# GroupNorm, 3x3 convolution and residual on one core: x moved by half image instead of by channel half of a half image

### What does this kernel compute?

```python
def reference(x, L0_conv_weight):          # x (32, 256, 64, 64) f32, weight (256, 256, 3, 3) f32
    return x + _L0_conv_ref(_gn(x), L0_conv_weight)

def _gn(v, G=32, eps=1e-5):                # mean and variance over 8 channels of one image
    g = v.reshape(B_, G, C_ // G, H_, W_)
    m = jnp.mean(g, axis=(2, 3, 4), keepdims=True)
    s = jnp.var(g, axis=(2, 3, 4), keepdims=True)
    return ((g - m) / jnp.sqrt(s + eps)).reshape(v.shape)
# _L0_conv_ref: 3x3 convolution, stride 1, padding 1, computed by FFT in the reference
```

### Which lines change?

The views of x and out have the channel half behind the partition, one transfer takes both channel halves of a half image, and there is one semaphore for each half image and direction where there were two. A store waits for the second channel half's `x_done`. ScalarE sums image 0 in the order h, c where it had c, h.

```diff
--- before.py
+++ after.py
@@ -35,8 +35,8 @@
     PAIR_BANKS = (((0, 1), (2, 3)), ((4, 5), (0, 1)))
     END_BANKS = ((2, 3), (4, 5))
 
-    x_v = x.rearrange("n (c p) (h r) w -> n h c p (r w)", p=P, h=2)
-    out_v = out.rearrange("n (c p) (h r) w -> n h c p (r w)", p=P, h=2)
+    x_v = x.rearrange("n (c p) (h r) w -> n h p c (r w)", p=P, h=2)
+    out_v = out.rearrange("n (c p) (h r) w -> n h p c (r w)", p=P, h=2)
     w_v = weight.rearrange("(c p) i a b -> c p (i a b)", p=P)
 
     with ExitStack() as ctx:
@@ -101,8 +101,8 @@
         prod = ctx.enter_context(nc.psum_tensor("prod", [P, 8, NPIX], f32))
 
         w_loaded = [sem(f"w_loaded{c}") for c in range(CH)]
-        x_loaded = [[sem(f"x_loaded{h}{c}") for c in range(CH)] for h in range(2)]
-        stored = [[sem(f"stored{h}{c}") for c in range(CH)] for h in range(2)]
+        x_loaded = [sem(f"x_loaded{h}") for h in range(2)]
+        stored = [sem(f"stored{h}") for h in range(2)]
         const_step = sem("const_step")
         const_ready = sem("const_ready")
         wscale_step = sem("wscale_step")
@@ -183,38 +183,34 @@
 
         @block.sync
         def _(sp):
-            def load(i, par, h, c):
-                sp.dma_start(xbuf[:, par, h, c, :], x_v[i, h, c]).then_inc(x_loaded[h][c], 16)
+            def load(i, par, h):
+                sp.dma_start(xbuf[:, par, h], x_v[i, h]).then_inc(x_loaded[h], 16)
 
             def image(i, par, more):
                 for h in range(2):
-                    for c in range(CH):
-                        sp.wait_ge(x_done, 4 * i + 2 * h + c + 1)
-                        sp.dma_start(out_v[i, h, c], xbuf[:, par, h, c, :]).then_inc(stored[h][c], 16)
-                    for c in range(CH if more else 0):
-                        wait_all(sp, (stored[h][c], 16 * i + 16), (x_loaded[h][c], 16 * i + 32))
-                        load(i + 2, par, h, c)
+                    sp.wait_ge(x_done, 4 * i + 2 * h + 2)
+                    sp.dma_start(out_v[i, h], xbuf[:, par, h]).then_inc(stored[h], 16)
+                    if more:
+                        wait_all(sp, (stored[h], 16 * i + 16), (x_loaded[h], 16 * i + 32))
+                        load(i + 2, par, h)
 
             for c in range(CH):
                 sp.dma_start(wraw[c], w_v[c]).then_inc(w_loaded[c], 16)
-            for c in range(CH):
-                for h in range(2):
-                    load(0, 0, h, c)
+            for h in range(2):
+                load(0, 0, h)
             for h in range(2):
                 if h == 1:
                     for l in range(2):
                         sp.wait_ge(inner_added[l], 16)
-                for c in range(CH):
-                    sp.wait_ge(x_loaded[h][c], 16)
-                    load(1, 1, h, c)
+                sp.wait_ge(x_loaded[h], 16)
+                load(1, 1, h)
             with sp.Fori(0, IMAGES // 2 - 1) as two:
                 image(2 * two, 0, True)
                 image(2 * two + 1, 1, True)
             image(LAST - 1, 0, False)
             image(LAST, 1, False)
             for h in range(2):
-                for c in range(CH):
-                    sp.wait_ge(stored[h][c], 16 * IMAGES)
+                sp.wait_ge(stored[h], 16 * IMAGES)
 
         @block.gpsimd
         def _(pool):
@@ -259,8 +255,8 @@
         def _(act):
             def add_up(i, par, h, c):
 
-                before = 2 * c + h if isinstance(i, int) and i == 0 else 4 * i + 2 * h + c
-                wait_all(act, (x_loaded[h][c], 16 * (i + 1)), (squares_ready, CH * i), (sums_ready, before))
+                before = 4 * i + 2 * h + c
+                wait_all(act, (x_loaded[h], 16 * (i + 1)), (squares_ready, CH * i), (sums_ready, before))
                 nc.scalar.activation(xbuf[:, par, h, c, :], xbuf[:, par, h, c, :], ACT.Copy,
                                      accum_out=sums[:, CH * h + c:CH * h + c + 1]).then_inc(sums_ready, 1)
 
@@ -423,8 +419,8 @@
             act.wait_ge(table_ready, 1)
             act.wait_ge(wrec_ready, 1)
             nc.scalar.activation(wraw[0], wraw[0], ACT.Copy, scale=wrec[:, 0:1]).then_inc(w_scaled_act, 1)
-            for c in range(CH):
-                for h in range(2):
+            for h in range(2):
+                for c in range(CH):
                     add_up(0, 0, h, c)
             square_up(0, 0, 0)
             square_up(0, 0, 1)
```

### Where does the old version spend its time?

One profiled execution on the slowest core, in us unless ns is written; L12 is line 12 of the kernel. 1 busy time (PEld: TensorE's weight loads), 2 busy tenths in 40 slices (PEclk: granted clock), 3 DMA queues, 4 the chain that ended last, 5 costly groups with the idle time before them and its releaser, 6 DMA issues.

```text
span 2724.4 us, 39264 instructions
## 1 busy us (share of the span) xinstructions
PE 2677.9 (98%) x15420; PEld 1515.2 (56%) x15420; DVE 2553.4 (94%) x2740; ACT 2132.1 (78%) x1875; POOL 225.6 (8%) x272
## 2 busy tenths in 40 slices
PE   5999999999999999999999999999999999999999
PEld 3555555555555555555555555555555555555555
DVE  8899999999999999999999999999999999999997
ACT  7887787777777877877778778778777787787773
POOL 1100000000000000000000000000000000000000
PEclk8999999999999999999999999999999999999999
DMA  5775665665665756756756657667567566576653
GB/s 154 155 176 137 151 172 126 159 172 115 172 162 123 177 141 144 175 125 156 174 115 172 165 120 177 144 141 173 129 155 173 115 171 167 119 177 147 138 116 93
DMA packets 75056, 406.98 MB, mean 149 GB/s; under 512 B 8304, under 2 KB 8816, under 8 KB 41968
## 3 DMA queue, kind: packets, MB, share of 16 engines
q0 software_dynamic: 37840, 135.55, 37.4%
q1 hardware_dynamic: 37152, 270.81, 26.4%
HBM read 136.58 MB, written 134.22 MB: 99 GB/s over the span
## 4 chain that ended last, share of the span: by engine, by line
PE 95%; ACT 1%; DVE 0%; issue 0%; DVEq 0%; ACTq 0%
PE prod L497 71%; PE prod L510 24%; ACT xn L286 0%; ACT xn L270 0%; ACT v_hi L307 0%; DVE xbuf L783 0%; DVE xbuf L775 0%; DVE sumdiff L731 0%; DVE item L650 0%; DVE item L646 0%; DVE diff L711 0%; ACT v_lo L303 0%; ACT first L314 0%; DVE sumdiff L730 0%; DVEq L42 0%
## 5 line engine op out<-in xcount | busy, mean ns | idle before, releaser
L497 PE MATMUL prod<-v_hi,u_hi 128*128 128x504 f16 (+1 forms) x3072 | 1166.8, 380 | 7.3 <-DVE v_lo L678 4.1
L497 PE MATMUL prod<-v_lo,u_hi 128*128 128x504 f16 (+1 forms) x3072 | 1166.8, 380 | 0.0
L497 PE MATMUL prod<-v_hi,u_lo 128*128 128x504 f16 (+1 forms) x3072 | 1166.8, 380 | 0.0
L303 ACT ACTIVATE v_lo<-item 128x2048 f16<-128x2048 f32 x255 | 486.8, 1909 | 311.7 <-DVE item L653 188.1
L510 PE MATMUL prod<-v_hi,ue_hi 128*128 128x256 f16 x2048 | 559.0, 273 | 6.1 <-issue 2.7
L510 PE MATMUL prod<-v_hi,ue_lo 128*128 128x256 f16 x2048 | 558.9, 273 | 0.0
L510 PE MATMUL prod<-v_lo,ue_hi 128*128 128x256 f16 x2048 | 558.8, 273 | 0.0
L497 PEld LDWEIGHTS prod<-v_hi,u_hi 128*128 128x128 f16 x3072 | 301.1, 98 | 364.5 <-issue 7.9
L497 PEld LDWEIGHTS prod<-v_hi,u_lo 128*128 128x128 f16 x3072 | 301.1, 98 | 363.2 <-issue 0.7
L497 PEld LDWEIGHTS prod<-v_lo,u_hi 128*128 128x128 f16 x3072 | 301.1, 98 | 356.0 <-issue 0.6
L307 ACT ACTIVATE v_hi<-item 128x2048 f16<-128x2048 f32 x255 | 484.0, 1898 | 0.0
(11 more groups left out here) (117 smaller groups left out, 2331.2 us busy)
## 6 DMA issues: line engine op xcount, KB each, us to landing
xbuf<-in_x_dram SPq DMA_DIRECT2D x128, 1024.0 KB, 6.6
out_dram<-xbuf SPq DMA_DIRECT2D x128, 1024.0 KB, 4.3
v_lo<-item POOLq DMA_DIRECT2D x255, 512.0 KB, 6.2
xbuf<-in_L_conv_weight_dram SPq DMA_DIRECT2D x1, 1152.0 KB, 5.4
item<-in_L_conv_weight_dram SPq DMA_DIRECT2D x1, 1152.0 KB, 7.7
ue_lo<-xbuf POOLq DMA_DIRECT2D x2, 256.0 KB, 4.5
u_lo<-v_lo POOLq DMA_DIRECT2D x1, 384.0 KB, 5.0
u_lo<-sumdiff POOLq DMA_DIRECT2D x1, 384.0 KB, 6.5
```

The source lines that it names most:

```text
L303: nc.scalar.activation(v_lo[:, k, :], item[:, k % 2, :], ACT.Copy, scale=-1.0).then_inc(nhi_ready, 1)
L497: ins = nc.tensor.matmul(bank[:, :, o0:o1], w[:, 2 * k + b, col:col + P], v[:, ci, :, b, o0 + kw - 1:o1 + kw - 1], start=(n == 0), stop=(n ...
```

### How long did it take before?

| | us |
|---|---|
| median of 3 runs | 2725.47 (2725.43 to 2726.0) |
| the profiled execution | 2726.15 |
| its span | 2724.4 |
| PE busy | 2677.9 (98%) |
| DVE busy | 2553.4 (94%) |
| ACT busy | 2132.1 (78%) |
| load of x, issue to landing, median (128 of them) | 6.6 |
| store of x, issue to landing, median (128 of them) | 4.3 |
| mean granted TensorE clock | 0.995 |

### What was expected?

The prediction took TensorE to bound the steady part, leaving only the ends to cost time: 2725.5 + 1.9 (start) + 1.6 (end) = 2729.0 us, range 2726.5 to 2732.0.

### Did it help?

Run time went up by 1.7%.

| | before | after |
|---|---|---|
| median of 4 | 2725.7 us (2725.43 to 2726.0) | 2772.7 us (2770.56 to 2774.69) |
| ratio, 95% interval | | 1.0172 [1.0155, 1.0190] |
| the profiled execution, its span | 2726.15, 2724.4 us | 2770.56, 2768.8 us |
| TensorE idle in the span | 46.5 us | 82.8 us |

The kernel is 47 us slower, where 3.5 had been forecast. TensorE's idle time grew by 36.3 us and its busy time by 8.1 us, from 2677.9 to 2686.0. First the transfers of the page after: kind, count, size, median time from issue to landing. Two loads of 6.6 us have become one of 12.8 us.

What follows compares the result with a forecast made beforehand.

Steps and rivals of the forecast that it cites:

- TensorE bounds the middle: Steady part: TensorE busy 42.00 of 42 us between 1305 and 1347, so only data later than its slack would cost time.
- The landing of the refill near 15.5 us after the store: Middle: both channel halves land near 1323.5, so the second-half sum at 1321.40 slips by about 2 us.
- The slack of ScalarE: Middle: 3.31 us of waiting soon after the second-half sum absorbs the slip, so TensorE should feel nothing.
- the strongest way to the other side: Each image: late refill pushes ScalarE's eviction and high-part work past its slack, 0.5 us in 30 images, about 2744 us; slower 0.17.
- The two ends: Start: two sums instead of one follow image 0's last load, 1.9 us; end: a double last store, 1.6 us more.

### Why was the prediction wrong?

**The main cause, in one place.** The change made a kernel of 2725.7 us take 2772.7. Of the 47 us, about 43 come from the refill of `xbuf` landing too late in each image: with the accumulating transfers cut to their first 128 of 2048 columns (most low parts left out) and nothing else altered, the same double transfers took 2729.5 us, and the kernel before with the same cut 2727.0. A second half image is now stored in one piece (6.5 us against 4.3), refilled only after that, by a load of 12.8 us, and usable only as a whole. In the middle of the kernel ScalarE's first sum of that half started 19.9 us after the releasing store instead of 13.35 and ScalarE idled 6.5 us for it, 186.8 us in total over the kernel. With the sums moved down ScalarE's program, to 25.3 and 30.3 us after the store, and all transfers kept, the kernel took 2733.7 us.

**TensorE bounds the middle: right for the kernel before, and the reason why the small delays do nothing.** With the stores by channel half again and the loads double (2729.05 us, sums waiting 1.2 us on average) and with the loads by channel half again and the stores double (2728.8 us, a wait of 2.2 us in the middle), TensorE was busy for all of the 2000 us from 500 to 2500, as before. After the change it was busy 1974 of them.

**The landing of the refill near 15.5 us after the store: this step failed.** The prediction had the whole half land near 1323.5, and so the sum slip by 2 us. It was built from 2.5 us for each further megabyte, read at the start of the kernel, where no accumulating transfer runs; 15.5 us would be some 6.5 for the store and 9 for the load. The store was right (6.45), but the load took 13.3 where the trace was read, and the refill landed 19.9 us after the store. The rows of before could have warned: an accumulating transfer goes out 5.9 us after the store, and the one at 1313.92 took 9.8 us to land, against 5.7 for one outside the loads (1331.94). Before, the first load was nearly done and the second 1.2 us under way when it went out; they took 5.8 and 7.2 us, and the accumulating transfer, which has time, took the 9.8. A load starting 6.6 us after the store starts behind it and runs beside it and the next one, and all three are slow: 13.3, 8.3 and 9.8 us. With stores by channel half the load went out 1.4 us ahead of the first and took 10.1 us in the median; with the accumulating transfers cut it took 7.4. The Trainium skill, page DMA: Bandwidth & Descriptors, section Queues, rings and completion order, says that each DMA engine takes turns between the queues that have work for it, packet by packet. The trace agrees as far as it goes: at a busy share of 0.99 to 1.03 the load and an accumulating transfer together moved 174 and 204 GB/s, the load with these transfers cut down 355.

**The slack of ScalarE: failed by its limit.** The prediction set a slip of 2 us against 3.31 us of waiting after the second sum, and against 3.4 us between that sum's end and what follows, which is the same gap. For 2 us that holds, as the waits of 1.2 to 2.2 us without loss show. For 6.5 us it doesn't. The prediction also overlooked what stands between the two sums: an eviction that VectorE's gathering of product B waits for. VectorE waited 64.4 us in total for it, in 28 waits, where between 200 and 2600 us the kernel before has none; its idle time ahead of all such gatherings rose from 76.5 to 110.7 us. It has little to give, being busy 94% of the span. TensorE at last waited 36.1 us for the inner eviction, about 1.1 us an image, where it had waited 1.9 us in all.

**What the prediction held to be the strongest way to the other side was the right one.** It named this mechanism, a refill so late that ScalarE's evictions slip, but priced it at 0.5 us in each of 30 images, without any row behind that figure. From the first matmul to VectorE's last instruction the span grew by 2719.2 - 2677.8 = 41.4 us, 1.4 us for each of 30 images. 1.1 of them are TensorE's wait. An estimate for 0.16 more: the last product ahead of a wait is counted busy for its whole 0.27 us, where otherwise the next starts after 0.11; the rest is open. The way was seen; its price was about a third of the measured one, and slower by over 0.2% had a chance of 0.17 only.

**The two ends, forecast as 1.9 us at the start and 1.6 at the end: right in kind, the start too high.** At the start the last channel sum of image 0 began at 20.72 us, not 18.85, but the first matmul at 42.65 instead of 41.31, 1.3 us later and not 1.9: before, VectorE was still busy with weights until 21.43 and took the sums up 0.6 us late anyway. At the end the last store took 6.4 us from its issue, as forecast, and the tail after VectorE's last instruction grew from 5.3 to 6.9 us, 1.6 as forecast. Together that is 2.9 us of the 47. Three kernels without the loss in the middle fit it only roughly: with only the start changed 3.1 us above the one before, with only the end 2.9, with both, and the accumulating transfers cut, 3.5. The 1.8 and 1.3 us by which the first two lie above their end are less than these times resolve. Their granted clock between 41 and 101 us was 0.91 and 0.92 where the kernel before had 0.95, which may be a part of it; no run settles it.

**Size of a transfer.** It was not the main cause: transfers of one channel half that start and are waited for like double ones took 2758.8 us. The 14 us between that and the changed kernel are 1.3 us of start and, for the rest, as far as the traces show, a pair of loads that lets the sum start earlier than the double one, by 1 us in the middle and with 0.3 us less waiting on average. Why the pair is quicker beside the accumulating transfers was not tried.

### What carries over to other kernels?

Where a buffer goes store, refill, use, count from the instruction that releases the store to the first reader that an in-order engine cannot pass, and compare it with the sum of both transfers; merging them drops the overlap of store and load and the first half's early landing. Take the length of a transfer from rows in which the same other queues are busy: here 7.4, 10.1 or 12.8 us for the same 2 MB, by what ran beside it and when it was issued. Where the merged transfers landed late, splitting either direction brought back 44 of the 47 us and moving the reader later 39; not all of the change had to be undone.

### What did the runs show of the hardware?

What the DMA engines move at full busy share depends on the kind of transfer: plain stores and loads 397 GB/s (kernel before, 1308 to 1312), accumulating transfers between SBUF tiles alone 140 GB/s (1320 to 1324). So a full DMA share does not say how fast a load will be.

Between 101 and 143 us the changed kernel was granted a mean TensorE clock of 0.96, the one before 1.00. The clock fell to the lower of the two levels, 1.2 GHz, for some 3 us after 135, behind a wait of 1.94 us that ended at 134.53. This does not belong to the change: the kernel before has a wait as long there and keeps the upper level, but has 0.50 from 82 to 84 us and 0.51 from 84 to 85, and the kernel before with its accumulating transfers cut down has 0.50 from 134 to 137. What decides it was not tried.

```profile
101.00:143.00 42.00, 38.96 (x220) 21.91 (x218) 39.24 (x45) 36.35 (x33) 3.45 (x5) 0.96 0.71 160
```
